# An axial attention block with an MLP: the MLP parts moved between queries and projection, and casts shared out anew

## The chip, the cores and the metric

The kernel runs on one core of one Trainium2 chip. The metric is the device time of one execution in microseconds (us); of several executions the median counts.

## What is computed

The input x is 8 images of 256 channels, 56 x 56. The first 128 channels are attended along rows (branch x), the other 128 along columns (branch y, the transposed image). Each branch is a multi-head attention over sequences of 56 with 4 heads of 128, with a relative bias:

```
q, k, v = conv1x1(x)                       # 128 -> 4 heads of 128
att = softmax(q^T k * 128**-0.5 + bias)    # 56 x 56 per sequence and head
out = conv1x1(att v) + x                   # 512 -> 128
```

Then the two branches are joined and go through a channel mix and an MLP:

```
net = conv1x1(cp, [ax, ay]) * ls1 + x      # 256 -> 256
h   = gelu(conv1x1(m1, net))               # 256 -> 512
y   = conv1x1(m2, h) * ls2 + net           # 512 -> 256
```

Everything is float32. The kernel computes each large product from three products of rounded parts: with a = a_hi + a_lo and w = w_hi + w_lo (the hi part is the value rounded to the matrix unit's replicated-float32 format, the lo part the rest), it adds w_lo a_hi, w_hi a_lo and w_hi a_hi in PSUM (`three`, L350 to L353). So each operand needs a cast (hi) and a subtraction (lo) ahead of its matmuls.

## The kernel before

**Folded weights.** At the start W_q and W_k are multiplied into one matrix u per head, and W_v and W_p into one matrix o per head (`query_weights`, `output_weights`). So a sequence needs queries u = (W_q W_k) x, scores u^T x, probabilities, z = P x (weighing), and a projection o z.

**Quads and groups.** The loop runs over 56 quads (`PHASES`, the variable q), each being two blocks (hs = 0, 1) of 8 sequences of one branch. A quad has four groups, k = 0 to 3, numbered g = 4q + k. The function `phase` writes one quad's instructions for each engine; quads 7 to 52 are in a hardware loop of two quads (`Fori`), the others are written out. The order on every engine is this hand-written order; semaphores alone tie the engines together.

**TensorE in group k** (L491 to L519): `scores(g + 1)` for the next group (L392, 32 small float32 matmuls), `probs_t(g)`, four transposes of the probabilities (L403), `query` of one head in PSUM bank ps_un[0], a quarter of the projection of the quad before (`project`, 12 matmuls of 224 columns, bank ps_un[1]), `query` of a second head, again in ps_un[0], and `weigh` of group g (L424, 56-row tiles in pairs, banks ps_z). Then, from quad 6 on, the MLP part for block c = q - 6: at k = 0 `compress` (12 matmuls), at k = 1 `expand` (24 matmuls, four output tiles in the two banks ps_mlp, so tiles 2 and 3 wait for the gelu of tiles 0 and 1), at k = 2 and k = 3 a half each of `contract` (12 matmuls).

**VectorE** does the softmax (`softmax_a`: add the bias L779, maximum L784; `softmax_b`: subtract, L791, tile below; `softmax_c`: sum L798, reciprocal L803, multiply L807), the low parts of the probabilities (`probs_lo`, L814, needed by `weigh`) and of z (`weighed_lo`, L822), the casts of x (`columns_hi`, L766) and of the token-major x (`rows_hi`, L772), the adds of the MLP (`add_net` L848, `add_out` L869, `add_input_y` L835) and the hi and lo parts of the hidden values (`hidden_hi` L855, two tiles at a time, `hidden_lo` L862 for tiles 0 and 1).

**ScalarE** evacuates the transposes (L618), queries (`query_out`, L606), z (L626) and the projection (`project_out`, L649), takes the exponential (L613) and the gelu (`hidden`, L669), and casts the MLP's input (`split_cpin`, L654) and net (`split_net`, L661). Exponential and gelu need different function tables; two tiny ops on `warm` (L683, L693) change them ahead of time.

**GpSimd** makes the other low parts: of x (L985), of the rows (L990), of the MLP's input half (L1029), of net (L1035) and of hidden tiles 2 and 3 (L1042), and adds half of the MLP's input (L1025).

**SyncE (SP)** issues all loads and stores in one queue: per quad the rows and columns of the quad after the next step, the store of a finished block and the load of the residual (`load_tail`).

The tile `mo` holds in turn the hi and lo parts of the MLP's input, those of net, and the lo part of the hidden values, so `hidden_lo` waits until the expansion has read net's parts (`m1_done`, L861).

After the last quad the blocks 50 to 55 remain, for which only the MLP is left: `for c in range(FIRST, BLOCKS)` on each engine.

## Time and profile before

| | |
|---|---|
| median of 3 runs | 1971.87 us (1967.01 to 1974.77) |
| profiled execution | 1973.3 us |
| its span, first to last instruction | 1971.5 us |
| mean granted TensorE clock | 0.993 of full speed |
| TensorE busy (matmul) | 1886.9 us, 96% |
| VectorE busy | 1598.4 us, 81% |
| ScalarE busy | 1218.4 us, 62% |
| GpSimd busy | 692.3 us, 35% |
| DMA | 107.26 MB, mean 54 GB/s |

Busy time is the time in which an engine had at least one instruction running. Matmuls overlap: the duration of one is longer than the distance to the next, so distances between starts tell what a stretch costs. L12 is line 12 of the kernel; most split products have the lines L351 to L353, whatever they compute, and are told apart by their tiles.

### The profile page before, as it was taken

How to read it: one execution, taken by the hardware profiler on the slowest of the kernel's cores; microseconds unless marked ns; L12 is line 12 of the kernel's file. 1: busy time of each engine (PE TensorE's matmuls, PEld its weight loads, DVE VectorE, ACT ScalarE, POOL GpSimd, SP SyncE). 2: the span in 40 equal slices, each digit the busy share in tenths (PEclk: the TensorE clock that was granted, in tenths of full speed). 3: DMA queues.
4: the chain of work that ended last, by engine and by line, in shares of the span. 5: the costliest groups of instructions: out<-in, count | busy, mean ns of one | idle time of the engine just before them, and what ended most of it. 6: DMA issues, size and time to landing. Idle time of an engine off the chain costs nothing.

```text
span 1971.5 us, 53803 instructions
## 1 busy us (share of the span) xinstructions
PE 1886.9 (96%) x18208; PEld 1622.8 (82%) x18208; DVE 1598.4 (81%) x2764; ACT 1218.4 (62%) x2453; POOL 692.3 (35%) x518
## 2 busy tenths in 40 slices
PE   7899999999999999999999999999999999999988
PEld 5777888888888888888888888888888888888777
DVE  6988878888888888888888888888888888888743
ACT  4566666666656666666666666666666566667532
POOL 1423333333333333333333333333333333333242
PEclk9999999999999999999999999999999999999999
DMA  4111111112111111111121111111111111111111
GB/s 129 39 41 46 53 54 49 61 47 65 47 62 50 51 61 51 58 49 56 47 65 47 52 60 51 57 51 55 47 65 47 61 51 55 57 52 58 46 40 47
DMA packets 54275, 107.26 MB, mean 54 GB/s; under 512 B 7632, under 2 KB 27088, under 8 KB 54224
## 3 DMA queue, kind: packets, MB, share of 16 engines
q1 hardware_dynamic: 54080, 106.56, 17.2%
q8 instruction: 33, 0.54, 0.1%
q14 instruction: 18, 0.15, 0.0%
q10 hardware_dynamic: 144, 0.02, 0.0%
HBM read 80.86 MB, written 25.69 MB: 54 GB/s over the span
## 4 chain that ended last, share of the span: by engine, by line
PE 57%; DVE 21%; issue 11%; ACT 8%; DMA 2%; POOL 1%; DVEq 1%; ACTq 0%; SPq 0%; POOLq 0%
PE ps_mlp L351 9%; PE ps_score L392 7%; PE ps_mlp L352 7%; PE ps_mlp L353 7%; PE ps_un L351 5%; PE ps_un L353 5%; PE ps_un L352 5%; PE ps_z L424 5%; DVE below L791 4%; PE ps_pt L403 3%; ACT L693 3%; DVE score L779 3%; DVE net L848 3%; DVE z_lo L822 3%; DVE pt_lo L814 2%
## 5 line engine op out<-in xcount | busy, mean ns | idle before, releaser
L606 ACT ACTIVATE u<-ps_un,u_bias 128x448 f32<-128x448 f32 x448 | 283.6, 633 | 24.2 <-PE ps_un L353 21.0
L352 PE MATMUL ps_mlp<-mo,m_hi 128*128 128x448 f32 x800 | 292.0, 365 | 0.0
L990 POOL TENSOR_TENSOR xt_lo<-xt,xt_hi 128x512 fp32r<-128x512 f32 x112 | 149.1, 1331 | 372.9 <-DVE xt_hi L772 372.9
L392 PEld LDWEIGHTS ps_score<-xs,u 128*56 128x56 f32 x7168 | 204.2, 132 | 76.5 <-issue 61.1
L822 DVE TENSOR_TENSOR z_lo<-ps_z,z_hi 128x448 fp32r<-128x448 f32 x448 | 257.0, 614 | 3.3 <-ACT z_hi L626 3.3
L353 PE MATMUL ps_un<-z_hi,o_hi 128*128 128x224 f32 x896 | 247.2, 276 | 0.0
L352 PE MATMUL ps_un<-z_lo,o_hi 128*128 128x224 f32 x896 | 245.7, 274 | 0.0
L351 PE MATMUL ps_un<-z_hi,o_lo 128*128 128x224 f32 x896 | 245.4, 274 | 0.0
L392 PE MATMUL ps_score<-xs,u 128*56 128x56 f32 x7168 | 233.5, 218 | 12.2 <-ACT u L606 11.8
L618 ACT ACTIVATE pt_hi<-ps_pt 128x448 fp32r<-128x448 f32 x224 | 120.6, 539 | 194.6 <-PE ps_pt L403 194.1
L613 ACT ACTIVATE expd<-below 120x448 f32<-120x448 f32 x224 | 129.6, 579 | 179.9 <-DVE below L791 174.9
L626 ACT ACTIVATE z_hi<-ps_z 128x448 fp32r<-128x448 f32 x448 | 220.5, 552 | 1.2 <-PE ps_z L424 1.0
L351 PE MATMUL ps_un<-x_hi,u_lo 128*128 128x448 f32 x448 | 189.8, 424 | 21.5 <-ACT u L606 19.3
L1042 POOL TENSOR_TENSOR mo<-hid,hid_hi 128x896 fp32r<-128x896 f32 x56 | 118.8, 2122 | 232.1 <-DVE hid_hi L855 232.1
L855 DVE CAST hid_hi<-hid 128x896 fp32r<-128x896 f32 x112 | 73.0, 652 | 153.6 <-ACT hid L669 153.6
L798 DVE TENSOR_REDUCE row_sum<-expd 120x8 f32<-120x448 f32 x224 | 137.7, 615 | 73.6 <-ACT expd L613 73.5
L1029 POOL TENSOR_TENSOR mo<-hid,mo 128x448 fp32r<-128x448 f32 x50 | 57.6, 1152 | 385.3 <-ACT mo L654 385.3
L791 DVE TENSOR_TENSOR below<-score,row_max 120x448 f32<-120x448 f32 x224 | 184.7, 825 | 0.0
L985 POOL TENSOR_TENSOR x_lo<-xs,x_hi 128x448 fp32r<-128x448 f32 x112 | 138.4, 1236 | 123.1 <-DVE x_hi L766 123.1
L807 DVE TENSOR_TENSOR prob<-expd,row_rec 120x448 f32<-120x448 f32 x224 | 170.0, 759 | 7.7
L351 PE MATMUL ps_mlp<-mo,m_lo 128*128 128x448 f32 x400 | 157.0, 392 | 19.5 <-ACT hid L669 17.5
L351 PEld LDWEIGHTS ps_un<-z_hi,o_lo 128*128 128x128 f32 x896 | 171.9, 192 | 4.5 <-issue 1.4
(146 smaller groups left out, 4970.7 us busy)
## 6 DMA issues: line engine op xcount, KB each, us to landing
xs<-xseq SPq DMA_DIRECT2D x112, 224.0 KB, 2.7
xt<-xtok SPq DMA_DIRECT2D x224, 112.0 KB
x_tail<-xtail SPq DMA_DIRECT2D x53, 448.0 KB, 3.5
out<-net SPq DMA_DIRECT2D x53, 448.0 KB, 2.8
xs<-xtail SPq DMA_DIRECT2D x3, 448.0 KB, 3.9
out<-u SPq DMA_DIRECT2D x3, 448.0 KB, 2.7
ay<-wq SPq DMA_DIRECT2D x2, 256.0 KB, 3.9
ay<-wk SPq DMA_DIRECT2D x2, 256.0 KB, 4.5
```

The source lines that it names most:

```text
L351: mm(ps, w_lo, a_hi, start=first, stop=False)
L352: mm(ps, w_hi, a_lo, start=False, stop=False)
L353: return mm(ps, w_hi, a_hi, start=False, stop=last)
L392: last = mm(ps_score[PAD * h:PAD * h + L, at:at + L], u[:, hs, n, 2 * hp + h, :], xs[:, hs, n * L:(n + 1) * L], start=True, stop=True)
L606: nc.scalar.activation(u[:, hs, :, h, :], ps_un[bk][:, 0:BLK].rearrange("p (s i) -> p s i", i=L), ACT.Identity, bias=u_bias[:, br, h:h + 1 ...
L626: nc.scalar.activation(weighed(z_hi, buf, k, sq), weighed_ps(sq), ACT.Copy).then_inc(made, 1)
L791: nc.vector.tensor_tensor(below[:, :].rearrange("p (n j) -> p n j", j=L), score[:, :].rearrange("p (n j) -> p n j", j=L), row_max[:, :].un ...
L798: nc.vector.tensor_reduce(row_sum[:, :], expd[:, :].rearrange("p (n j) -> p n j", j=L), AX_X, ALU.add).then_inc(summed, 1)
L807: nc.vector.tensor_tensor(prob[:, :, 0:L], expd[:, :].rearrange("p (n j) -> p n j", j=L), row_rec[:, :].unsqueeze(2).to_broadcast([QR, 8, L]),
L822: nc.vector.tensor_tensor(weighed(z_lo, buf, k, sq), weighed_ps(sq), weighed(z_hi, buf, k, sq).bitcast(F32), ALU.subtract).then_inc(made, 1)
L985: nc.gpsimd.tensor_tensor(x_lo[:, hs, :], xs[:, hs, :], x_hi[:, hs, :].bitcast(F32), ALU.subtract).then_inc(xlo_made, 1)
L990: nc.gpsimd.tensor_tensor(xt_lo[:, hs].rearrange("p a c -> p (a c)"), xt[:, hs].rearrange("p a c -> p (a c)"), xt_hi[:, hs].rearrange("p a ...
```

## The change

- **TensorE**: the order within a group becomes scores, transposes, both queries (banks 0 and 1), MLP part, projection (bank 0), weighing. The MLP parts come a group later: at k = 0 the second half of the contraction of the block before, at k = 1 the compression, at k = 2 the expansion (tiles 0 and 1 ahead of the projection, 2 and 3 behind it), at k = 3 the first half of the contraction.
- **hid_lo**, a new buffer, holds the low part of the hidden values in place of `mo`; the waits for `m1_done` ahead of the low parts go.
- **Casts**: the cast of x for half 0 and both casts of the rows go from VectorE to ScalarE; the casts of net go from ScalarE to VectorE, into `add_net`. The hidden values are cast in three pieces (tiles 0 and 1, 2, 3), and GpSimd subtracts tiles 2 and 3 one at a time.
- **VectorE's order**: `weighed_lo` of a group moves into the next group, behind `softmax_b` and ahead of `probs_lo`; the input additions move to k = 0 of the quad that uses them (GpSimd's too).
- **SP's queue**: the column load of half 0 comes ahead of the store, the tail load ahead of the column load of half 1.
- **After the last quad**: hidden tiles are cast and subtracted one at a time, three subtractions on VectorE, one on GpSimd; the compression of block 50 stands between the second and third of the last four projections.

```diff
             def phase(q, later, c=None):                      # SyncE
...
+                if later:
+                    rows(0)
+                    cols_of(0)
+                if c is not None and known(c):
+                    store(c - 1, nets[0])
+                if later:
+                    rows(1)
+                if c is not None:
+                    sp.wait_ge(net_made, 2 * c + 2)
+                    load_tail(c + 1)
+                if later:
+                    cols_of(1)
...
             def phase(q, cur, prev, later, c=None, buf=0):    # TensorE
...
-                        pe.wait_ge(u_out, 2 * g + 6)
-                        query(j, hs, br, 2 * ((k + 1) % 2), 0)
+                        pe.wait_ge(u_out, 2 * g + 5)
+                        pe.wait_ge(o_out, 2 * g)
+                        query(of, hs, br, 2 * ((k + 1) % 2), 0)
+                        pe.wait_ge(u_out, 2 * g + 6)
+                        query(of, hs, br, 2 * ((k + 1) % 2) + 1, 1)
+                    if c is not None:
+                        if k == 0 and known(c):
+                            contract(c - 1, 1)
+                        if k == 1:
+                            compress(c)
+                        if k == 2:
+                            expand(c, (0, 1))
+                        if k == 3:
+                            contract(c, 0)
                     if prev is not None:
-                        pe.wait_ge(o_out, 2 * g)
-                        project(q, prev[0], k, 1, 1 - buf)
-                    if queried:
-                        pe.wait_ge(u_out, 2 * g + 7)
-                        query(j, hs, br, 2 * ((k + 1) % 2) + 1, 0)
+                        if later is not None or k == 0:
+                            pe.wait_ge(u_out, 2 * g + 7)
+                        else:
+                            pe.wait_ge(o_out, 2 * g)
+                        project(q, prev[0], k, 0, 1 - buf)
+                    if c is not None and k == 2:
+                        expand(c, (2, 3))
                     weigh(g, 2 * q + k // 2, k // 2)
                     weigh_pairs(k % 2, k // 2)
-                    if c is not None:
-                        if k == 0:
-                            compress(c)
-                        if k == 1:
-                            expand(c)
-                        if k == 2:
-                            contract(c, 0)
-                        if k == 3:
-                            contract(c, 1)
...
             def phase(q, cur, prev, later, c=None, buf=0):    # ScalarE
...
+                    probs_hi(g)
+                    if later is not None or k == 0:
+                        j, hs, br = 2 * q + (k + 3) // 2, (k + 3) // 2 % 2, (cur if k == 0 else later)[0]
+                        for e in range(2):
+                            query_out(2 * g + 6 + e, j, hs, 2 * ((k + 1) % 2) + e, br, e)
+                    if later is not None or k < 3:
+                        exps(g + 1)
                     if c is not None:
                         if k == 0:
                             split_cpin(c, 0, hid, mo)
+                            split_cpin(c, 1, hid, mo)
                         if k == 2:
+                            nc.scalar.activation(warm[:, :], cols[:, 0:1], ACT.Gelu)
+                            hidden(c, 0, ps_mlp[0])
+                            hidden(c, 1, ps_mlp[1])
+                    if later is not None and k == 0:
+                        columns_hi(q + 1, 0)
+                    if known(q) and k == 1:
+                        rows_hi(q, 1)
+                    if later is not None and k == 3:
+                        rows_hi(q + 1, 0)
                     if prev is not None:
+                        project_out(g, k, 0, *prev)
+                    if c is not None and k == 2:
+                        hidden(c, 2, ps_mlp[0])
+                        hidden(c, 3, ps_mlp[1])
                     z_out(g, k, buf)
+                    if c is not None and k == 2:
+                        nc.scalar.activation(warm[:, :], cols[:, 0:1], ACT.Exp)
...
             def add_net(c, dst, banks, stores, hi):           # VectorE
...
+                dve.wait_ge(cp_done, 2 * c + 4)
+                dve.wait_ge(m1_done, 4 * c + 4)
+                for t in range(T):
+                    dve.wait_ge(net_made, 2 * c + 1 + t)
+                    nc.vector.tensor_copy(hi[:, t, :], dst[:, t, :]).then_inc(nethi_made, 1)
...
+            def phase(q, cur, later, c=None, buf=0):
                 for k in range(4):
                     g = 4 * q + k
+                    if c is not None and k == 3:
+                        hidden_hi(c, 3, 1)
+                    ahead = later is not None or k < 3
+                    if ahead:
+                        softmax_a(g + 1, (cur if k < 3 else later)[0])
+                        softmax_b(g + 1)
+                    if k > 0:
+                        weighed_lo(g - 1, k - 1, buf)
+                    elif known(q):
+                        weighed_lo(g - 1, 3, 1 - buf)
+                    if c is not None and k == 0:
+                        add_input_y(c, q, hid)
+                    probs_lo(g)
+                    if ahead:
+                        softmax_c(g + 1)
                     if c is not None:
                         if k == 0:
                             if known(c):
                                 add_out(c - 1, 1, nets[0], ps_mlp)
+                            split_cpin_y(c, hid, mo[:, 0:2], mo[:, 2:4])
                         if k == 1:
+                            add_net(c, nets[0], ps_mlp, 16 * c + 16, mo[:, 0:2])
                         if k == 3:
                             add_out(c, 0, nets[0], ps_mlp)
+                    if later is not None and k == 2:
+                        columns_hi(q + 1, 1)
+                    if c is not None and k == 2:
+                        hidden_hi(c, 0, 2)
+                        hidden_lo(c)
+                        hidden_hi(c, 2, 1)
...
+                for t in range(FT):                           # VectorE, after the last quad
+                    late_hidden_hi(c, t)
+                    if t != 2:
+                        late_hidden_lo(c, t)
...
             def phase(q, later, c=None):                      # GpSimd
                 for k in range(4):
+                    if c is not None and k == 0:
+                        add_input_x(c, q, hid)
+                        split_cpin_x(c, hid, mo[:, 0:2], mo[:, 2:4])
+                    if later and k % 2 == 0:
+                        columns_lo(q + 1, k // 2)
+                    if known(q) and k == 1:
                         rows_lo(2 * q + 1, 1)
+                    if c is not None and k == 1:
+                        split_net(c, net[:, :, :], mo[:, 0:2], mo[:, 2:4])
+                    if c is not None and k >= 2:
+                        split_hidden(c, k)
+                    if later and k == 3:
                         rows_lo(2 * q + 2, 0)
```

## Rows read from the trace of the kernel before

**Rows 1.** Busy time by stretch: span, PE, PEld, DVE, ACT, POOL, clock, DMA share, GB/s.

```profile
1000.00:1200.00 200.00, 195.36 (x1915) 168.21 (x1914) 167.66 (x289) 127.89 (x259) 69.80 (x52) 1.00 0.17 52
```

**Rows 2.** Timeline of TensorE: start, duration, instruction, count, idle before it and releaser.

```profile
1017.52 0.27 PE L424 MATMUL ps_z<-pt_hi,xt_hi 56*128 56x224 f32 x2
1017.72 0.47 PE L351 MATMUL ps_mlp<-hid_hi,m_lo 128*128 128x448 f32 x1
1018.02 0.37 PE L352 MATMUL ps_mlp<-mo,m_hi 128*128 128x448 f32 x1
...
1020.05 0.36 PE L353 MATMUL ps_mlp<-hid_hi,m_hi 128*128 128x448 f32 x1
1020.34 1.04 PE L392 MATMUL ps_score<-xs,u 128*56 128x56 f32 x32
1021.31 0.64 PE L403 MATMUL ps_pt<-ident,prob 120*128 120x120 f32 x4
...
1022.40 0.27 PE L351 MATMUL ps_un<-z_hi,o_lo 128*128 128x224 f32 x1
...
1023.73 0.38 PE L351 MATMUL ps_un<-x_hi,u_lo 128*128 128x448 f32 x1
...
1025.30 0.47 PE L351 MATMUL ps_mlp<-mo,cp_lo 128*128 128x448 f32 x1
```

**Rows 3.** Timeline of TensorE in the early quads, without MLP.

```profile
144.94 0.27 PE L424 MATMUL ps_z<-pt_hi,xt_hi 56*128 56x224 f32 x2
145.15 1.04 PE L392 MATMUL ps_score<-xs,u 128*56 128x56 f32 x32
```

**Rows 4.** Timeline of TensorE: the group with the expansion, and two quads' first scores.

```profile
168.04 1.04 PE L392 MATMUL ps_score<-xs,u 128*56 128x56 f32 x32
...
1027.93 1.04 PE L392 MATMUL ps_score<-xs,u 128*56 128x56 f32 x32
...
1032.01 0.47 PE L351 MATMUL ps_un<-x_hi,u_lo 128*128 128x448 f32 x1 [0.53 <-ACT u L606]
...
1036.95 0.47 PE L351 MATMUL ps_mlp<-mo,m_lo 128*128 128x448 f32 x1 [0.60 <-ACT hid L669]
...
1039.57 1.04 PE L392 MATMUL ps_score<-xs,u 128*56 128x56 f32 x32
...
1832.85 1.04 PE L392 MATMUL ps_score<-xs,u 128*56 128x56 f32 x32
```

**Rows 5.** Timeline of GpSimd and VectorE: two groups of the same quad.

```profile
1021.51 0.62 DVE L779 TENSOR_TENSOR score<-ps_score,rel 120x448 f32<-120x448 f32 x1 [0.38 <-PE ps_score L392]
...
1030.48 2.26 POOL L1035 TENSOR_TENSOR mo<-net,mo 128x448 fp32r<-128x448 f32 x2 [2.83 <-ACT mo L661]
...
1032.02 1.21 DVE L791 TENSOR_TENSOR below<-score,row_max 120x448 f32<-120x448 f32 x1
...
1048.35 0.61 DVE L779 TENSOR_TENSOR score<-ps_score,rel 120x448 f32<-120x448 f32 x1
...
1050.06 0.62 DVE L791 TENSOR_TENSOR below<-score,row_max 120x448 f32<-120x448 f32 x1
1051.32 0.62 DVE L798 TENSOR_REDUCE row_sum<-expd 120x8 f32<-120x448 f32 x1 [0.64 <-ACT expd L613]
...
1052.80 1.16 DVE L822 TENSOR_TENSOR z_lo<-ps_z,z_hi 128x448 fp32r<-128x448 f32 x2
```

**Rows 6.** Timeline of ScalarE.

```profile
1022.69 0.64 ACT L606 ACTIVATE u<-ps_un,u_bias 128x448 f32<-128x448 f32 x1 [0.16 <-PE ps_un L353]
...
1033.86 1.28 ACT L693 ACT_TABLE_LOAD   x1
```

**Rows 7.** Waits from 1850 to 1972 us, and busy time of the last stretch.

```profile
PE ps_z L351 <- POOL mo L1042: 7.0, 5, 2.0
PE ps_z L351 <- DVE mo L862: 6.0, 5, 3.1
...
1900.00:1972.00 72.00, 57.75 (x246) 50.24 (x246) 25.22 (x33) 16.72 (x29) 24.53 (x18) 0.91 0.13 45
```

More of the change, by code:

```diff
@@ L108, in axial_block_kernel @@
         hid_hi = sb("hid_hi", [P, FT, BLK], F32R)
+        hid_lo = sb("hid_lo", [P, FT, BLK], F32R)
         mo = sb("mo", [P, FT, BLK], F32R)
@@ L468, in expand_tile, with expand @@
                 last.then_inc(m1_done, 1)
-            def expand(c):
-                for t in range(FT):
+            def expand(c, tiles):
+                for t in tiles:
                     if t >= 2:
@@ L476, in expand, with contract_tile @@
                     expand_tile(c, ps_mlp[t % 2], t, mo[:, 0:2], mo[:, 2:4])
-            def contract_tile(c, ps, t, order=(2, 3, 0, 1)):
-                for n, i in enumerate(order):
-                    if t == 0 and n % 2 == 0:
-                        pe.wait_ge(hidhi_made, 2 * c + 3 + i // 2)
-                        pe.wait_ge((hidlo_a_made, hidlo_b_made)[i // 2], c + 2)
+            def contract_tile(c, ps, t, late=False):
+                for i in range(FT):
+                    if late and t == 0:
+                        pe.wait_ge(late_hi_made, 4 * (c - FIRST) + i + 1)
+                        if i == 2:
+                            pe.wait_ge(late_lo2_made, c - FIRST + 1)
+                        else:
+                            pe.wait_ge(late_lo_made, 3 * (c - FIRST) + min(i, 2) + 1)
+                    if not late and t == 0:
+                        pe.wait_ge(hidhi_made, 3 * c + 3 + max(i, 1))
+                        if i < 2:
+                            pe.wait_ge(hidlo_a_made, c + 2)
+                        else:
+                            pe.wait_ge(hidlo_b_made, 2 * c + 1 + i)
                     last = three(ps[:, 0:BLK], m2_hi[:, i, t * P:(t + 1) * P], m2_lo[:, i, t * P:(t + 1) * P],
-                                 hid_hi[:, i, :], mo[:, i, :], n == 0, n == FT - 1)
+                                 hid_hi[:, i, :], hid_lo[:, i, :], i == 0, i == FT - 1)
                 last.then_inc(m2_done, 1)
@@ L534, in _ @@
                 pe.wait_ge(u_out, m - 1)
-                query(1, 1, br0, m % NH, m % 2)
+                query(0, 1, br0, m % NH, m % 2)
             pe.wait_ge(ident_made, 2)
@@ L1047, in phase, with split_hidden @@
-            def phase(q, later, c=None, then=None):
-                for k in range(4):
-                    if c is not None:
-                        if k == 0:
-                            split_cpin_x(c, hid, mo[:, 0:2], mo[:, 2:4])
-                        if k == 1:
-                            split_net(c, net[:, :, :], mo[:, 0:2], mo[:, 2:4])
-                        if k == 2:
-                            split_hidden(c)
-                    if known(q) and k == 0:
-                        rows_lo(2 * q + 1, 1)
-                    if later and k % 2 == 0:
-                        columns_lo(2 * q + 2 + k // 2, k // 2)
-                    if then is not None and k == 3:
-                        add_input_x(then, q, hid if later else cpin_late)
-                    if later and k == 1:
+            def split_hidden(c, t):
+                pool.wait_ge(hidhi_made, 3 * c + 3 + t)
+                nc.gpsimd.tensor_tensor(hid_lo[:, t, :], hid[:, t, :], hid_hi[:, t, :].bitcast(F32),
+                                        ALU.subtract).then_inc(hidlo_b_made, 1)
@@ L1069, in _ @@
             columns_lo(0, 0)
[L1070 removed]
+            columns_lo(0, 1)
             rows_lo(0, 0)
```

248 lines of the change are left out of this document (101 added, 147 removed).

## The prediction, made before the changed kernel was run

> **What bounds the kernel now.** First the busy time by stretch: in the middle TensorE is busy 195.4 of 200 us, VectorE 167.7 (84%), ScalarE 64%, GpSimd 35% [rows 1]. So TensorE's stream sets the time, and VectorE has only a sixth in hand. A busy share says nothing of lost pitch inside a stream, so next TensorE's timeline. A group (k = 0 to 3; four make a quad) with an MLP part of 12 matmuls lasts from scores to scores 7.59 us (1020.34 to 1027.93) [rows 2, 4]; without the MLP part it lasts, up to where the MLP part begins, 4.96 (1020.34 to 1025.30) [rows 2]. Inside the MLP part matmuls follow each other by 2.03/10 = 0.203 us (1018.02 to 1020.05), but the second comes 0.30 after the first and the scores 0.29 after the last [rows 2]. In the early quads, which have no MLP, the scores follow the last weighing matmul by 0.21 (144.94 to 145.15), and an MLP part follows it by 0.20 (1017.52 to 1017.72) [rows 2, 3]. So the MLP part between weighing and scores costs one extra bubble of 0.10 + 0.09 = 0.19 us.
>
> Last, the longest group of the quad, k=1 with the 24 expanding matmuls. Without waits it would be 7.58 + 12 x 0.203 = 10.02; the one shown takes 11.64 and holds two waits, one for the evacuation of the first query (the second goes to the same bank), one for the first hidden tile [rows 4]. From the scores' start at 168.04 to that at 1832.85 there are 49 quads, (1832.85 - 168.04)/49 = 33.98 us each; without waits 3 x 7.58 + 10.02 = 32.76. So 1.22 us a quad is waiting, nearly all in k=1.
>
> **The change, part by part.** Times below are from the start of a group's scores.
>
> *1. TensorE's order.* The MLP part now stands between queries and projection. The first bubble goes: second query and projection already run in each other's wake without one, 12 matmuls of projection in 1.33 (1022.40 to 1023.73) [rows 2], and all three use full 128-row weights, while scores, transposes and weighing don't. Four bubbles a quad, 4 x 0.19 = 0.76. A stall-free quad is 32.00: three groups of 7.39 and k=2 with 9.83. The reading against it is that the bubble belongs to the start of any MLP part; then nothing is gained (a rival below).
>
> By the Trainium skill, TensorEngine Tiling (Array Packing), Key Properties, changing the tiling mode drains TensorE while changing the tile doesn't; by that rule the whole 0.76 goes, and the forecast stays; if the waits made the bubble, none would go, and it would be 1925. The rows with and without MLP agree with the rule and don't prove it.
>
> *2. The waits of k=1.* The queries use banks 0 and 1, and the projection, in bank 0, starts 2.4 us after the queries instead of at once. The first query's evacuation began 1.38 after the transposes and took 0.64 (1021.31, 1022.69) [rows 2, 6]: out at 3.0, wanted at 5.1, so that wait goes. Expansion is split, tiles 0 and 1 before, 2 and 3 behind the projection (1.33 us): the first gelu must then be done at 2.7 + 2.4 + 1.35 = 6.45. ScalarE has the exponential out at about 4.3 (below is done at 3.0, two query evacuations lie before it), then the table load of 1.28 with its warming op of 0.2 [rows 6], then gelu at 5.8 to 6.4. It just fits. 1.22 x 49 = 60 us could go.
>
> *3. What VectorE now does ahead of the weighing.* Its order becomes score, max, below, weighed_lo of the group before, probs_lo. From the row of scores (1048.35) to the end of below (1050.06 + 0.62) are 2.33 with probs_lo inside [rows 5], 1.8 without. VectorE starts 1.17 after the scores (1020.34, 1021.51), below is done by 3.0, then two z_lo 1.16 and probs_lo, 0.6 like its like: done at 4.9, at k=0 with the moved input addition (0.6) at 5.5. The weighing starts at 6.45: 0.9 or more in hand. The softmax's rest takes 1.48 (1051.32 to 1052.80): probabilities at 6.4 to 7.0, wanted by the transposes at 7.39 + 0.97 = 8.36 [rows 2, 5]. So neither chain binds in a group with MLP.
>
> *4. GpSimd's shadow on VectorE.* The same below took 0.62 at 1050.06 and 1.21 at 1032.02, while GpSimd ran two subtractions from 1030.48 to 1032.74 [rows 5]; it ended half a us after them. So an SBUF-to-SBUF op can be held for a whole GpSimd op. VectorE loses one cast of x and both casts of the row data to ScalarE (0.4 to 0.9 each) and gains two casts of net: its own work per quad falls from 28.5 (84% of 33.98) to about 28. In 32.35 that is 86%. ScalarE gets three casts and loses two, some 22 us of 32: no bound.
>
> *5. Net's split, the tightest chain.* Compression at k=1 ends at 5.25. VectorE adds the two halves behind the probabilities, to about 7.8, and casts them to 8.4; GpSimd's two subtractions (2.26 [rows 5]) then end at 10.4 to 10.6, beyond the next group's start at 7.39. The expansion of k=2 starts at 7.39 + 2.7 = 10.1 with the first half and needs the second 0.6 later. Between no wait and one of 1.1 (the second cast held by GpSimd's first subtraction) I take 0.35 a quad, nearer the first, because the cast is queued before that subtraction is released. Below nothing is excluded: there is nothing left to gain there.
>
> *6. SP's queue.* The column load of half 0 is moved ahead of the store, the row load of half 1 behind it; the tail load now stands ahead of the last column load. Store waits for out at about 8.3 of k=0, row load for the row split at about 6.2 of k=1, tail load for net at 7.8; the last column load is free at 1.1 of k=2 (scores of k=2) and its data are wanted four us later. Each is in time; cost 0. If the row split came over 4 us late, the columns would be late next.
>
> *7. hid_lo's own buffer and hidden casts in three pieces.* The low part no longer waits for expansion's end, so contraction at k=3 has all it needs by about 1.8, wanted at 2.7. Cost 0: it is covered by the scores and queries.
>
> Middle: 49 x (33.98 - 32.35) = 80, less 4 for the hesitations at the loops' entry, which the mean of 33.98 holds and I leave: 76. The last quad gives 1 more.
>
> *8. Early quads (24 groups without MLP).* The last four take (168.04 - 145.15)/4 = 5.72 each now, where 4.96 would do [rows 3, 4]. The weighing would start at 4.1, but probs_lo is done at 4.9: a group of about 5.9, 0.2 more: loses 5 (bounds: gains 4, if VectorE's lighter load counts more, loses 12).
>
> *9. The end (six blocks of MLP alone).* There TensorE waited 7.0 us for GpSimd's and 6.0 for VectorE's half of hid's low part, and the granted clock over the last 72 us was 0.91: 0.18 of it at the lower level (1.2 GHz), some 6 us lost [rows 7]. Cast and subtraction by tile let contraction start after one tile (0.9 us) instead of two, with GpSimd taking one tile in place of two. I take 9 of the 13, and half of the clock's loss. The first block's compression now has contraction and two projections ahead of it, which covers VectorE's split; about 1 gained net. Total 13 (bounds: 2 and 25).
>
> **Sum:** 1973.3 - 76 - 1 + 5 - 13 = 1888.3, against the profiled execution's own time (span 1971.5 and 1.8 around it); that execution lies 1.4 above the median of the runs shown, 1971.87, inside their spread. Forecast 1888.
>
> **Rivals.**
> - *The bubble isn't removed* (it belongs to the start of a stretch with new waits). For: the MLP part has waits that projection hasn't. Against: the second query and the projection have waits too, and no bubble. Time: 49 x 0.76 = 37 more, 1925. Chance 0.08.
> - *The second cast of net is held.* It begins as GpSimd's first subtraction is released; held for 1.15, it makes net's low part and VectorE's next score late. Wait in k=2 1.2 instead of 0.35: 42 more, 1930. For: below at 1032.02 was held just so. Chance 0.15. The Trainium skill, SBUF — State Buffer (Reading the diagram), says that the shared port pair is an exclusive lock, taken for the whole instruction by the one that starts first, the other fully blocking; by that rule this rival holds where GpSimd is first, and the row of below agrees.
> - *VectorE becomes the bound; slower.* GpSimd has ten ops a quad. If eight of them each hold below, prob or a cast for 0.9, VectorE has 28 + 7.2 = 35.2 of work, and TensorE waits for the probabilities. Over 34.1 a quad the change loses. 49 x (35.2 - 33.98) = 60 slower, with -13 and +5: 2025. Against: VectorE ran 84% now with holds of that kind in it. Chance 0.04.
> - *Nothing waits in the middle*: 49 x 0.35 = 17 less, with the end at its better bound, 12 less: 1859. Chance 0.13.
>
> **Numbers.** The forecast (1868 to 1908) has 0.58, the rivals 0.08, 0.15, 0.04 and 0.13, mixtures 0.02. The range 1858 to 1931 takes in the fast case's price and the two slower gains, and leaves out the slow case and some of the edges. A measurement here tells about 0.5% (10 us) from no change. Faster 0.92, same 0.04, slower 0.04.
>
> **What would show it.** Groups from scores to scores of 7.4, and 9.8 to 10.2 for k=2 (right), 7.6 (bubble kept). The projection following the MLP part by 0.2 us. TensorE waiting for VectorE's probabilities or probs_lo in the middle would make point 3 wrong; for xlo or mo from GpSimd at k=2, the second rival. Waits in the last 100 us should fall from 13 to about 4, with a granted clock of 0.95 or more. Early groups of 5.9. VectorE over 90% busy would point to the slow case.

## The result, and the profile after

The changed kernel takes 1866.69 us (median of 4 runs, 1863.54 to 1867.81), the kernel before beside it 1972.48; the ratio is 0.9465 with a 95% interval from 0.9442 to 0.9488. The forecast was 1888, the range 1858 to 1931: right in direction and range, 21 us too slow. The profiled execution has a span of 1865.4 us.

From the page of the profile of the changed kernel, the busy times and the chain that ended last:

```profile
PE 1822.5 (98%) x18208; PEld 1657.8 (89%) x18208; DVE 1674.8 (90%) x2783; ACT 1283.1 (69%) x2508; POOL 691.2 (37%) x568
...
PE 92%; DVE 3%; issue 2%; DMA 1%; POOL 1%; ACT 1%; SPq 0%; DVEq 0%; ACTq 0%
```

92% of the chain is TensorE's own work, where the page of before had 57%, with 21% VectorE in it. VectorE's busy share rose from 81% to 90%, and yet its share of the chain fell to 3%. The same middle stretch as in [rows 1], in the windows' view:

```profile
1000.00:1200.00 200.00, 200.00 (x2029) 183.95 (x2028) 185.00 (x306) 143.90 (x284) 75.87 (x63) 1.00 0.18 57
```

TensorE is busy 200.00 of 200 us; the waits view of 600 to 1500 us holds no wait of a matmul, only 8.6 us of weight loads ahead of the weighing. VectorE is at 92.5%, ScalarE 72%, GpSimd 38%.

TensorE's timeline of the changed kernel, from the end of k=2 over k=3 to the next quad's first group, the same places as in [rows 2]:

```profile
1029.76 0.27 PE L437 MATMUL ps_z<-pt_hi,xt_hi 56*128 56x224 f32 x2
1029.96 1.04 PE L405 MATMUL ps_score<-xs,u 128*56 128x56 f32 x32
1030.93 0.63 PE L416 MATMUL ps_pt<-ident,prob 120*128 120x120 f32 x4
1031.33 0.45 PE L364 MATMUL ps_un<-x_hi,u_lo 128*128 128x448 f32 x1
...
1032.42 0.37 PE L366 MATMUL ps_un<-x_hi,u_hi 128*128 128x448 f32 x1
1032.63 0.37 PE L364 MATMUL ps_mlp<-hid_hi,m_lo 128*128 128x448 f32 x1
1032.84 0.36 PE L365 MATMUL ps_mlp<-hid_lo,m_hi 128*128 128x448 f32 x1
...
1034.86 0.37 PE L366 MATMUL ps_mlp<-hid_hi,m_hi 128*128 128x448 f32 x1
1035.06 0.27 PE L364 MATMUL ps_un<-z_hi,o_lo 128*128 128x224 f32 x1
...
1036.28 0.28 PE L366 MATMUL ps_un<-z_hi,o_hi 128*128 128x224 f32 x1
1036.48 0.37 PE L437 MATMUL ps_z<-pt_hi,xt_lo 56*128 56x224 f32 x2
...
1037.34 1.04 PE L405 MATMUL ps_score<-xs,u 128*56 128x56 f32 x32
```

From the last weighing matmul to the scores are 0.20 us; [rows 3] had 0.21. The MLP part begins 0.21 behind the last query matmul (1032.42 to 1032.63), goes on by (1034.86 - 1032.84)/10 = 0.202, and the projection follows its last matmul by 0.20: both bubbles of [rows 2] are gone. From scores to scores the group takes 7.38 instead of 7.58. The quads' length comes from the same pair of places as in [rows 4], the first scores of quad 6 and of quad 55:

```profile
175.61 1.04 PE L405 MATMUL ps_score<-xs,u 128*56 128x56 f32 x32
...
1740.10 1.04 PE L405 MATMUL ps_score<-xs,u 128*56 128x56 f32 x32
```

(1740.10 - 175.61)/49 = 31.93 us a quad, where before it was 33.98: 100.3 us less. From quad 7 on all quads are alike, k = 0 to 3 taking 7.37, 7.38, 9.81 and 7.38, or 31.94 together. Quad 6 takes 31.21, and the reason matters for the count: its k=0 has no block before it to contract, so it lacks 12 matmuls (12 x 0.203 = 2.4 us). It still takes 6.64 where 4.94 would do without a wait, as TensorE's row shows:

```profile
179.90 0.34 PE L364 MATMUL ps_un<-z_hi,o_lo 128*128 128x224 f32 x1 [1.35 <-DVE z_lo L854]
```

With the rows of the first scores the whole difference of the spans, 106.1 us, splits as follows: up to quad 6 the changed kernel is 175.61 - 168.04 = 7.6 slower, in the 49 quads 100.3 faster, behind them (1971.5 - 1832.85) - (1865.4 - 1740.10) = 138.65 - 125.3 = 13.35 faster. The half contraction that quad 6 lacks is done behind quad 55's start instead, because the MLP parts now come a group later. For the same matmuls the 49 quads gained 97.9 and the end 15.8.

### The profile page after: what moved, and what is told of

The parts are those of the page before. It is cut to its first block, busy times and chain, and to the rows that moved or that the text cites. A ratio compares the mean times of both kernels' runs of the same rounds, so it can differ in the third digit from the quotient of the medians.

```text
span 1865.4 us, 54544 instructions
## 1 busy us (share of the span) xinstructions
PE 1822.5 (98%) x18208; PEld 1657.8 (89%) x18208; DVE 1674.8 (90%) x2783; ACT 1283.1 (69%) x2508; POOL 691.2 (37%) x568
## 4 chain that ended last, share of the span: by engine, by line
PE 92%; DVE 3%; issue 2%; DMA 1%; POOL 1%; ACT 1%; SPq 0%; DVEq 0%; ACTq 0%
PE ps_score L405 11%; PE ps_mlp L366 11%; PE ps_mlp L364 11%; PE ps_mlp L365 11%; PE ps_z L437 10%; PE ps_un L364 10%; PE ps_un L366 10%; PE ps_un L365 10%; PE ps_pt L416 6%; DVE z_lo L854 1%; DVE score L811 1%; DVE row_max L816 1%; PE ps_z L364 0%; DVE hid_hi L905 0%; ACT u L634 0%
## 5 line engine op out<-in xcount | busy, mean ns | idle before, releaser
L634 ACT ACTIVATE u<-ps_un,u_bias 128x448 f32<-128x448 f32 x448 | 266.6, 634 | 27.6 <-PE ps_un L366 22.5
L839 DVE TENSOR_TENSOR prob<-expd,row_rec 120x448 f32<-120x448 f32 x224 | 237.6, 1061 | 7.7
L811 DVE TENSOR_TENSOR score<-ps_score,rel 120x448 f32<-120x448 f32 x224 | 139.4, 622 | 83.7 <-PE ps_score L405 83.1
L709 ACT ACTIVATE hid<-ps_mlp,cols 128x448 f32<-128x448 f32 x212 | 128.3, 629 | 93.1 <-PE ps_mlp L366 93.1
L689 ACT ACTIVATE ay<-ps_un,o_bias 128x112 f32 (+1 forms) x232 | 88.1, 468 | 141.4 <-PE ps_un L366 140.3
L365 PEld LDWEIGHTS ps_un<-z_lo,o_hi 128*128 128x128 f32 x896 | 171.1, 191 | 3.3
L366 PEld LDWEIGHTS ps_un<-z_hi,o_hi 128*128 128x128 f32 x896 | 171.8, 192 | 0.0
L823 DVE TENSOR_TENSOR below<-score,row_max 120x448 f32<-120x448 f32 x224 | 161.1, 719 | 7.7
L366 PE MATMUL ps_un<-x_hi,u_hi 128*128 128x448 f32 x448 | 164.9, 368 | 0.0
L365 PE MATMUL ps_un<-x_lo,u_hi 128*128 128x448 f32 x448 | 164.4, 367 | 0.0
```

The lines of the kernel that those rows point to most:

```text
L365: mm(ps, w_hi, a_lo, start=False, stop=False)
L366: return mm(ps, w_hi, a_hi, start=False, stop=last)
L634: nc.scalar.activation(u[:, hs, :, h, :], ps_un[bk][:, 0:BLK].rearrange("p (s i) -> p s i", i=L), ACT.Identity, bias=u_bias[:, br, h:h + 1 ...
L811: nc.vector.tensor_tensor(score[:, :].rearrange("p (h n j) -> p h n j", h=2, j=L), ps_score[0:QR, 0:QW].rearrange("p (h n j) -> p h n j", ...
L823: nc.vector.tensor_tensor(below[:, :].rearrange("p (n j) -> p n j", j=L), score[:, :].rearrange("p (n j) -> p n j", j=L), row_max[:, :].un ...
L839: nc.vector.tensor_tensor(prob[:, :, 0:L], expd[:, :].rearrange("p (n j) -> p n j", j=L), row_rec[:, :].unsqueeze(2).to_broadcast([QR, 8, L]),
```

## The experiments

Twelve kernels were run in three lots. Times are medians; in each lot the kernel before ran beside them (1971.43, 1962.02 and 1970.5). The changed kernel's own time is that of the result; it wasn't run again beside them, and the kernel before differs by 9 us between lots. So a few us between medians say little, and there the pieces of the traces are compared. Even these vary with the execution ahead of the first quad (run 5).

**1. The MLP part ahead of the weighing, in the kernel before.** TensorE's `phase` alone:

```diff
                         query(j, hs, br, 2 * ((k + 1) % 2) + 1, 0)
+                    if c is not None:
+                        if k == 0:
+                            compress(c)
...
                     weigh(g, 2 * q + k // 2, k // 2)
                     weigh_pairs(k % 2, k // 2)
-                    if c is not None:
-                        if k == 0:
-                            compress(c)
...
```

> Kernel before with one move: on TensorE the MLP part stands ahead of the weighing instead of behind it. If the bubble of 0.19 us comes from changing between 128-row and smaller tiles, the groups k=0, 2, 3 fall from 7.58 to 7.39 us; k=1, which waits for ScalarE in any case, may keep its length. In all 28 to 38 us less than before (1936 to 1945). If the bubble belongs to the start of an MLP part, the groups stay at 7.58 and nothing is gained.

It took 2228.89 us, 1.1312 times the time before (1.1288 to 1.1335): 257 us slower. TensorE's timeline in this kernel:

```profile
1009.96 0.47 PE L351 MATMUL ps_mlp<-mo,m_lo 128*128 128x448 f32 x1 [1.61 <-ACT hid L669]
...
1018.10 0.47 PE L351 MATMUL ps_un<-x_hi,u_lo 128*128 128x448 f32 x1 [1.12 <-ACT u L606]
...
1022.37 1.04 PE L392 MATMUL ps_score<-xs,u 128*56 128x56 f32 x32
...
1029.76 1.04 PE L392 MATMUL ps_score<-xs,u 128*56 128x56 f32 x32
...
1036.55 0.44 PE L351 MATMUL ps_mlp<-mo,cp_lo 128*128 128x448 f32 x1 [1.24 <-DVE mo L840]
```

The one group that doesn't wait, from 1022.37 to 1029.76, takes 7.39 us: the bubble is gone, by just the 0.19 worked out. The groups k = 2, 0 and 1 take 8.93, 9.03 and 13.5, with waits of 1.1 to 1.6 for ScalarE's query and gelu and VectorE's low part (the row at 1036.55). ScalarE's queue has `z_out` at the end of a group: with the weighing 2.4 us later, ScalarE stands there (113.5 us from 800 to 1400, in the waits view) and everything behind is late. So the rival, that the bubble belongs to the start of an MLP part, falls. Neither theory foresaw the rest: the move alone, without the other engines' orders, costs 13%.

**2 and 3. The MLP part elsewhere in the changed kernel**, between projection and weighing, and behind the weighing, with the expansion in one stretch. The edit of run 2; in run 3 the same lines, with the expansion of tiles 2 and 3, stand behind `weigh_pairs`:

```diff
-                    if c is not None:
-                        if k == 0 and known(c):
-                            contract(c - 1, 1)
...
                     if prev is not None:
...
                         project(q, prev[0], k, 0, 1 - buf)
+                    if c is not None:
+                        if k == 0 and known(c):
+                            contract(c - 1, 1)
...
                     if c is not None and k == 2:
                         expand(c, (2, 3))
                     weigh(g, 2 * q + k // 2, k // 2)
                     weigh_pairs(k % 2, k // 2)
```

> Changed kernel with the MLP part between projection and weighing (expansion's four tiles in one piece). No tile change is added, but the projection follows the queries at once and needs the first query's bank, which ScalarE has emptied only 3.0 us into the group where it is wanted at 2.7. Theory: 0.35 to 0.45 us a group of waiting for the query's evacuation, quads of 33.5 to 33.8 instead of 31.94, 1945 to 1960 us in all. If the place of the MLP part only mattered for the bubble, nothing changes (1867).

2044.54 us, 178 more than the changed kernel: twice what was expected. Its groups k = 0 to 3 take 9.11, 7.87, 10.21 and 8.44, 35.63 a quad. TensorE's timeline:

```profile
1022.26 0.37 PE L364 MATMUL ps_un<-z_hi,o_lo 128*128 128x224 f32 x1 [0.80 <-ACT u L634]
...
1031.41 0.34 PE L364 MATMUL ps_un<-z_hi,o_lo 128*128 128x224 f32 x1 [1.52 <-DVE z_lo L854]
```

k=1 holds the 0.5 that was expected. But k=0 waits 1.52 for VectorE's low part of z: that of the last group of the quad before is now made within k=0, and a projection that stands right behind the queries comes ahead of it. And k=3 waits 0.80 for a query evacuation that is held up by the function table's change at k=2. The MLP part between queries and projection covers both.

> As the run with the MLP part between projection and weighing, but behind the weighing: the same waits, plus one change of tile shape a group. Theory: 4 x 0.19 = 0.76 us more a quad than that run, 38 us more in all. Rival: no difference between the two.

2197.81 us, 153 more than run 2 where 38 were expected. Its quads take 38.5 instead of 35.6, and 0.76 of that would be bubbles; the rest is waits, above all a new one for the low part of the probabilities (18.3 us from 800 to 1400). This pair doesn't measure the bubble; run 1 and the changed kernel's own timeline do.

**4. The expansion whole, ahead of the projection:**

```diff
-                            expand(c, (0, 1))
+                            expand(c, (0, 1, 2, 3))
...
-                    if c is not None and k == 2:
-                        expand(c, (2, 3))
```

> Changed kernel with all four expanding tiles ahead of the projection. The third tile is then wanted 5.1 us into k=2, while the first gelu is done at about 6.0 (table load and exponential lie before it). Theory: 0.9 to 1.6 us more in k=2 (9.81 now), 50 to 80 us in all. Rival: the split of the expansion hides nothing, k=2 stays at 9.8.

1921.9 us, 55 more. k=2 takes 10.88 instead of 9.81, all other groups as before the edit. The waits of TensorE from 800 to 1400 us, one a quad:

```profile
PE ps_mlp L364 <- ACT hid L707: 14.4, 18, 0.8
```

The split hides 1.07 us a quad.

**5. Both row casts back on VectorE**, the first lines in ScalarE's `phase`, the second in VectorE's, behind `softmax_c`:

```diff
-                    if known(q) and k == 1:
-                        rows_hi(q, 1)
-                    if later is not None and k == 3:
-                        rows_hi(q + 1, 0)
...
+                    if known(q) and k == 1:
+                        rows_hi(q, 1)
+                    if later is not None and k == 3:
+                        rows_hi(q + 1, 0)
```

> Changed kernel with both casts of the row data back on VectorE, at k=1 ahead of net's addition and at k=3. VectorE has 2.8 us of idle time left in a quad of 31.94 and net's chain at k=1 some 0.4 us in hand. Theory: TensorE waits for net's low part at k=2, up to 0.6 us a quad: 5 to 30 us more than the changed kernel. Rival, VectorE isn't near its limit: no change.

1873.26 us, 7 more. k=2 takes 9.89 instead of 9.81, 4 us in all. The first scores of quad 6 are at 180.56 instead of 175.61, but the casts didn't do that: 4.7 of the 5 us stand ahead of the first quad, whose scores begin at 32.19 instead of 27.50. The windows' view of the two kernels, the changed one first, shows the granted clock at 1.00 and at 0.80 there:

```profile
16.00:33.00 17.00, 14.64 (x124) 9.78 (x125) 13.76 (x24) 10.45 (x18) 2.67 (x2) 1.00 0.34 109
16.00:33.00 17.00, 16.64 (x113) 10.40 (x113) 9.28 (x18) 7.69 (x14) 0.00 (x0) 0.80 0.22 71
```

The late start isn't peculiar to this kernel (runs 1, 4 and 12 have it too). So the two casts cost about 4 us, just under what was expected: they hardly hurt.

**6. Another order on VectorE in the quads without MLP:**

```diff
-                    if ahead:
-                        softmax_a(g + 1, ...)
-                        softmax_b(g + 1)
                     if k > 0:
                         weighed_lo(g - 1, k - 1, buf)
...
+                    softmax_a(g + 1, ...)
                     probs_lo(g)
+                    softmax_b(g + 1)
```

> Changed kernel with another order on VectorE in the six quads without MLP only: low part of z of the group before, score and maximum, low part of the probabilities, then the subtraction. The weighing there waits for VectorE's low parts (groups of 6.0 us on average). Theory: 0.4 to 0.8 us less in each of 24 groups, 10 to 18 us in all, a kernel faster than the changed one. Rival: the early groups wait for something else (ScalarE, GpSimd), no change.

1866.25 us, the same. From the first quad's scores to those of quad 6 are 148.13 us (28.07 to 176.20), in the changed kernel 148.11 (27.50 to 175.61). The theory fell. First the changed kernel's early groups, TensorE's timeline with one row of VectorE's, scores to scores 6.60 and 5.79:

```profile
151.53 1.04 PE L405 MATMUL ps_score<-xs,u 128*56 128x56 f32 x32
...
155.77 0.34 PE L364 MATMUL ps_un<-z_hi,o_lo 128*128 128x224 f32 x1 [1.30 <-DVE z_lo L854]
...
158.13 1.04 PE L405 MATMUL ps_score<-xs,u 128*56 128x56 f32 x32
...
162.13 0.61 DVE L846 TENSOR_TENSOR pt_lo<-ps_pt,pt_hi 128x448 fp32r<-128x448 f32 x1
...
163.06 0.37 PE L437 MATMUL ps_z<-pt_hi,xt_lo 56*128 56x224 f32 x2 [0.39 <-ACT xt_hi L646]
...
163.92 1.04 PE L405 MATMUL ps_score<-xs,u 128*56 128x56 f32 x32
```

At k=0 the projection waits 1.30 for the low part of z; in other groups the weighing waits. The view names ScalarE's cast xt_hi for that, but the next group has no such cast and waits the same 0.39. In both the weighing begins 0.32 behind the end of VectorE's pt_lo (162.74 and 163.06, 168.54 and 168.86), so that is what it waited for. With the new order the waits view of the edited kernel (104 to 178 us) has others:

```profile
DVE row_sum L830 <- ACT expd L653: 7.8, 12, 0.7
PEld ps_pt L416 <- DVE prob L839: 7.3, 10, 1.9
...
PE ps_pt L416 <- DVE prob L839: 5.7, 6, 1.8
```

The probabilities are late instead, and the exponential is waited for. The rival's "no change" came true, but its reason did so only in a small part (TensorE waits 3.4 us there for GpSimd's low part of x). A group is a loop through VectorE: scores at 158.13, VectorE's ops from 159.21 to 162.74, weighing at 163.06, the next scores at 163.92. The reading from the two traces is that an order only chooses which of VectorE's products closes the loop; no run made its work there shorter.

**7. Late hidden tiles in pairs again**, two at a time on both engines (each function now takes the tiles t and t + 1):

```diff
-                for t in range(FT):
-                    late_hidden_hi(c, t)
-                    if t != 2:
-                        late_hidden_lo(c, t)
+                late_hidden_hi(c, 0)
+                late_hidden_lo(c, 0)
+                late_hidden_hi(c, 2)
```

> Changed kernel in which, after the last quad, the hidden values are again cast and subtracted two tiles at a time, GpSimd taking tiles 2 and 3. Theory: the term of 13 us at the end is mostly this, so 8 to 13 us more. Rival: it came from the compression's place and the projections, 0 to 3 us more.

1872.03 us, 5 more. From the first scores of quad 55 to the end are 1869.9 - 1740.62 = 129.3, against 125.3 in the changed kernel and 138.65 before. So the tiles are worth 4.0 of the 13.35: more than the rival said, much less than the theory.

**8. The hidden values' low part in mo again**, with the waits that this needs (GpSimd's subtraction gets the same, and behind the last quad mo is used too):

```diff
                 dve.wait_ge(hidhi_made, 3 * c + 4)
-                nc.vector.tensor_tensor(hid_lo[:, 0:2, :].rearrange("p t n -> p (t n)"),
+                dve.wait_ge(m1_done, 4 * c + 8)
+                nc.vector.tensor_tensor(mo[:, 0:2, :].rearrange("p t n -> p (t n)"),
...
                 if dst is mo:
-                    act.wait_ge(m1_done, 4 * c + 4)
+                    act.wait_ge(m2_done, 2 * c + 2)
```

> Changed kernel with the hidden values' low part in mo again: VectorE's and GpSimd's subtractions wait until the expansion has read net's parts (9.0 us into k=2), and the cast of the MLP's input at k=0 waits for the contraction (5.3 instead of 3.9 us into k=0). Theory: the buffer isn't free to leave out, VectorE's queue stands still at k=2 for 1.5 us, of which it has 1.0 in hand: 20 to 60 us more. Rival, as the prediction's cost of 0 would have it also when undone: no change.

1871.13 us, 4 more, k=2 9.85 and 9.89 in turn. The theory of 20 to 60 fell; the prediction's cost of 0 for the buffer was near enough: it covers 0.06 us a quad.

**9. One more VectorE op in each group:**

```diff
+                    if c is not None:
+                        nc.vector.tensor_tensor(extra[:, :], rel_flat, rel_flat, ALU.subtract)
                     if later is not None and k == 2:
                         columns_hi(q + 1, 1)
```

> Changed kernel with one more VectorE subtraction of 120x448 (SBUF to SBUF, into a spare tile, 0.55 us of pitch) in each group from quad 6 on: 2.2 us a quad, of 2.76 us that VectorE is idle there. Theory: net's chain at k=1 has 0.4 us in hand, so TensorE begins to wait at k=2, and with GpSimd's shadow on the added ops a quad grows by 0.5 to 2 us: 25 to 100 us in all. Rival: idle time is idle time, 2.2 fit into 2.76 and nothing changes.

1905.96 us, 39 more. k=2 takes 10.58 instead of 9.81, the other groups 7.38. The waits and the busy time of the edited kernel:

```profile
PE ps_mlp L365 <- POOL mo L1082: 4.9, 18, 0.3
```

```profile
1000.00:1200.00 200.00, 198.34 (x1974) 179.71 (x1969) 191.47 (x325) 141.74 (x277) 76.33 (x60) 1.00 0.17 57
```

TensorE waits where the prediction had its tightest chain, for net's low part. VectorE is busy 95.7% and idle for 4.3%, and TensorE is late all the same: the chain that starts at k=1 got longer, while VectorE's idle time lies in other places. So the 2.76 us idle in a quad weren't 2.2 us of room.

**10. Net's casts back on ScalarE**, behind `z_out` at k=1:

```diff
-                add_net(c, nets[0], ps_mlp, 16 * c + 16, mo[:, 0:2])
+                add_net(c, nets[0], ps_mlp, 16 * c + 16, None)
...
+                    if c is not None and k == 1:
+                        split_net(c, net[:, :, :], mo[:, 0:2])
```

> Changed kernel with the two casts of net in the loop on ScalarE again, behind its evacuation of z at k=1. Net is there at 0.4 us of k=2, ScalarE is free at 1.2, so the casts end at 2.4, GpSimd's second subtraction at about 4.1, wanted at 3.3; the transposes' evacuation is 0.8 late. Theory: 0.7 to 1.5 us a quad, 35 to 75 us in all. Rival: the casts' place doesn't matter, no change.

1929.98 us, 63 more; k=2 takes 11.05, 1.24 more, and TensorE's wait is the one named:

```profile
PE ps_mlp L364 <- POOL mo L1088: 11.5, 18, 0.6
```

Of the two sets of casts that were put back, net's matter and those of the rows (run 5) hardly do. The cast of x for half 0 wasn't put back alone.

**11. The compression of block 50 ahead of the last projections** (`if k == 2` becomes `if k == 0` ahead of `late_compress(FIRST)`):

> Changed kernel with the compression of block 50 ahead of all four last projections instead of between the second and the third. Theory: TensorE waits for the input's low part, 1 to 3 us more, and at most as much again at the lower clock. Rival: no wait there, no change.

1868.37 us (1864.41 to 1870.3), span 1864.8: no difference to be told. TensorE waits 1.3 ahead of the compression, but from quad 55's first scores (1740.12) to the end are 124.7 us, against 125.3: the wait only moved ahead. The rival, no change, holds.

**12. Late input additions behind the hidden values.** In the loop over the last blocks, on VectorE and in the same way on GpSimd:

```diff
-                if c + 2 < BLOCKS:
-                    add_input_y(c + 2, PHASES, cpin_late)
                 for t in range(FT):
                     late_hidden_hi(c, t)
...
                 if c + 1 < BLOCKS:
                     add_net(c + 1, ...)
+                if c + 2 < BLOCKS:
+                    add_input_y(c + 2, PHASES, cpin_late)
```

> Changed kernel in which, after the last quad, the input additions of the block after next stand behind the hidden casts and net's addition on VectorE, and behind the subtractions on GpSimd, so that a late load of the residual (4 to 6 us of waiting in the trace) no longer holds the hidden values. Theory: the contractions of the blocks 51 to 53, now 6.1 to 7.5 us with waits of 0.2 to 1.5 ahead and stretches at the lower clock, come near 5.3: 3 to 8 us less, faster than the changed kernel. Rival: the load is then late for the next compression instead, no change.

1859.8 us (median of 5, 1857.12 to 1861.64), 6.9 less than the changed kernel; the ratio to the kernel before is 0.9444 (0.9419 to 0.9469), whose interval overlaps that of the changed kernel, while the times of the two don't. The end, from quad 55's first scores at 1742.65, is 117.2 us instead of 125.3; the medians differ by less, as this execution reached that place 2.5 us later. The first four contractions now take 4.65 from first to last start, where they took 5.3, 6.1, 7.5 and 6.1. In the waits of the last stretch, from 1770 us:

```profile
ACT x_hi L697 <- POOL u L1067: 31.4, 4, 8.0
POOL hid_lo L1087 <- DVE hid_hi L905: 21.3, 6, 5.0
DVE x_lo L872 <- ACT x_hi L697: 15.9, 6, 4.5
POOL xt_lo L1077 <- DVE xt_hi L887: 14.3, 6, 4.0
```

The only wait of a matmul left in this view is one of 0.2 us; the residual's load is waited for by no one, and ScalarE waits for the input that GpSimd now adds later, with time to spare. This is the fastest of the kernels here.

## Why the prediction was right, point by point

The time lies inside the range of 1858 to 1931, but 1.3 us below the band of 1868 to 1908 that had the chance of 0.58. In the middle it was the last rival, "nothing waits in the middle" (0.13), that came true; its better bound for the end didn't.

*Points 1 and 2, order and k=1's waits: right, in mechanism and size.* The stall-free quad was forecast as 32.00 and is 31.94, groups of 7.39 and 9.83 as 7.38 and 9.81. The bubble of 0.19 is gone in run 1 and in the changed kernel. The rule of the Trainium skill, TensorEngine Tiling (Array Packing), Key Properties, that a change of the tiling mode drains TensorE, agrees: what went is what stood at a change of tile shape. (The prediction says that scores don't use full 128-row weights. By the rows they do, but with 56 of 128 columns; the shape changes all the same.) Two banks and the split expansion take the waits out; without the split k=2 is 1.07 longer (run 4). What the prediction named only as cover for the query's evacuation covers more (run 2): the low part of z at k=0 and the query behind the table's change. Quad 6, the one with no MLP part at k=0, waits 1.35 us for just that low part.

*Point 5, net's split: the term that was mis-sized.* Forecast 0.35 us a quad between 0 and 1.1; measured 0. It is 17 of the 21 us by which the forecast was too slow. The chain itself is the right one: it's there that TensorE waits as soon as VectorE gets more to do (0.08 a quad in run 5, 0.77 in run 9) or the casts come later (1.24 in run 10). The second cast isn't held, as GpSimd's and VectorE's rows of the changed kernel show:

```profile
1009.92 1.22 POOL L1071 TENSOR_TENSOR mo<-hid,mo 128x448 fp32r<-128x448 f32 x1 [2.92 <-ACT mo L697]
1011.28 1.14 POOL L1027 TENSOR_TENSOR x_lo<-xs,x_hi 128x448 fp32r<-128x448 f32 x1
...
1020.67 2.34 POOL L1077 TENSOR_TENSOR mo<-net,mo 128x448 fp32r<-128x448 f32 x2 [2.04 <-DVE mo L887]
...
1010.03 0.62 DVE L846 TENSOR_TENSOR pt_lo<-ps_pt,pt_hi 128x448 fp32r<-128x448 f32 x1
...
1011.45 1.45 DVE L839 TENSOR_TENSOR prob<-expd,row_rec 120x448 f32<-120x448 f32 x1
...
1020.21 0.68 DVE L887 CAST mo<-net 128x448 fp32r<-128x448 f32 x2
1021.23 0.62 DVE L811 TENSOR_TENSOR score<-ps_score,rel 120x448 f32<-120x448 f32 x1 [0.34 <-PE ps_score L405]
```

The two casts run from 1020.21 to 1020.89; GpSimd's subtraction begins at 1020.67, when the second cast is under way, and ends at 1023.01, ahead of the 23.4 at which TensorE wants its second half (1020.15 + 2.67 + 0.6). Forecast were 3.0 to 3.2 us into k=2, it is 2.86.

*Points 3 and 4, VectorE: the mechanism right, its load mis-sized.* Forecast 86% busy, measured 92.5%. Forecast were 28 us a quad, measured are 0.925 x 31.94 = 29.5. What is missing is time in GpSimd's shadow: prob took 1.45 us at 1011.45, where GpSimd ran from 1011.28 to 1012.42, and its mean over all groups is 1061 ns instead of 759 before, while that of below fell from 825 to 719. prob now stands where GpSimd works. So does the low part of the hidden values: it takes 1.93 us a quad where it took 1.09. The rule of the Trainium skill, SBUF — State Buffer, Reading the diagram, that the shared port pair is taken for a whole instruction, agrees: prob ended 0.48 behind GpSimd's. It cost nothing, as point 3 had at least 1.4 us in hand for the probabilities. The prediction's sign "VectorE over 90% busy would point to the slow case" misled: VectorE was over 90% busy, and the middle came out at its fastest.

*The hesitations at the loops' entry, 4 us: half wrong.* Before, k=0 of quad 6 was 1.9 us longer than its like and k=1 of quad 8 1.5. The second went with the other waits; the first is still there with 1.7 us, and doesn't show only because quad 6 lacks 2.4 us of matmuls. The middle's error, 100.3 against 76, is thus point 5's 17, some 3 for a stall-free quad of 31.94 instead of 32.00, some 2 for the hesitations, and 2.4 for work that moved behind the quads, which the prediction didn't count on either side.

*Point 6, SP's queue, and point 7, the buffer: cost 0, right*: no load is waited for in the middle, and run 8 has 0.06 us a quad for the buffer. SP's order alone wasn't undone.

*Point 8, early quads: loses 7.6, forecast 5.* The last four take 6.02 each where they took 5.72, and 5.9 was forecast; beyond the weighing's wait, k=0 waits for the low part of z, which point 8 left out. Run 6 shows that another order costs the same. Some 2.5 of the 7.6 belong to the execution and not to the kernel: the last group of quad 2 takes 8.48 us at a granted clock of 0.83 (94 to 104 us), and 6.00 in the traces of runs 2, 4, 9 and 12. The kernel before has a slow spell at the same place, so how much of it cancels is open.

*Point 9, the end: 13.35, forecast 13 and 1 for the last quad; the sum right, the reasons half.* For the same matmuls it is 15.8, so the agreement is partly luck. TensorE's waits for the hidden values' low part fell from 13.0 us [rows 7] to 4.0 (the first row is of weight loads and not counted):

```profile
PEld ps_z L364 <- issue: 8.6, 12, 1.5
...
PE ps_z L364 <- POOL hid_lo L1087: 2.6, 4, 0.8
...
PE ps_z L364 <- DVE hid_lo L909: 1.4, 2, 1.2
```

and the granted clock of the last stretches is 1.00 and 0.97, where it was 0.91:

```profile
1765.00:1800.00 35.00, 34.08 (x199) 30.82 (x199) 20.77 (x32) 15.54 (x32) 16.60 (x13) 1.00 0.16 53
1800.00:1866.00 66.00, 57.00 (x258) 48.24 (x256) 39.30 (x66) 13.32 (x22) 23.02 (x19) 0.97 0.13 49
```

But tile by tile is only 4.0 of it (run 7), not most; the compression's place is nothing (run 11). From the first expansion of block 50 to the last contraction are 92.2 us before, 85.6 in run 7 and 81.7 in the changed kernel. The 6.6 between before and run 7 go with two contractions at the lower clock level (24 matmuls over 7.8 and 8.7 us in place of 6.2; part of them follow each other by 0.37 us instead of 0.20). The first stands behind a wait of 1.5 us that run 7 has too, without the fall of the clock. The second stands behind one of 3.5, in run 7 of 1.3, and its cause can be read one step further back. VectorE's queue waits for the residual's load ahead of the hidden values, in the kernel before (first row) longer than in run 7:

```profile
1913.51 0.62 DVE L835 TENSOR_TENSOR u<-ay,x_tail 128x448 f32<-128x448 f32 x1 [6.40 <-DMA x_tail<-xtail]
...
1814.61 0.62 DVE L867 TENSOR_TENSOR u<-ay,x_tail 128x448 f32<-128x448 f32 x1 [4.12 <-DMA x_tail<-xtail]
```

The load took 5.9 us from issue to landing before and 3.6 in run 7. Whether any part of the change did that, or the execution, no run tells; it stays open. Run 12 shows what this load costs where it still stands in the way.

## What to carry to other kernels

A part that is moved on the engine that sets the time takes its neighbours in the other engines' queues along: the same move of TensorE's MLP part is worth 0.19 us a group and costs 13% where the other orders stay (run 1). Look at what each stretch covers, not only at its own length. And an engine's idle share isn't room, nor is a high busy share a bound: VectorE at 92.5% held nothing up, and at 95.7% it cost 39 us. Find the one chain with the least in hand and count the added work against that. When traces of two kernels are compared, compare piece by piece from the start: here 5 us were lost ahead of the first quad in some executions and not in others.

## What the hardware showed that wasn't expected

VectorE's ops with an operand in PSUM weren't held by GpSimd: pt_lo took 0.62 at 1010.03 in the middle of GpSimd's op from 1009.92 to 1011.14 of the changed kernel, while prob was held. So was a cast: that of a hidden tile took 1.13 us at 1029.95, beside GpSimd's op from 1029.69 to 1030.84, where it takes 0.39 alone. Over the whole trace the 159 prob that start while GpSimd is at work, with 0.3 us or more to go, take 1.24 us on the mean, and the 59 that meet no op of GpSimd 0.62. pt_lo, score and the two reductions take 0.60 to 0.62 either way.

A change between small and full weight tiles costs TensorE 0.10 us on the way in (1031.33 to 1031.62 from first to second matmul, 0.29 instead of 0.20) and 0.09 on the way out (1036.28 to 1036.48, 0.20 instead of 0.11), 0.19 in all. At the second place the weighing's last operand, pt_lo, had been ready for 1.9 us.
